# A two-layer graph transformer on one core: VectorE turns heads in pairs, and every engine's order is laid out anew

**Trace summary.** How to read it: one execution, slowest core, us unless ns; L and a number is a source line. 1 busy time by engine, 2 the same in 40 slices (tenths; PEclk the granted TensorE clock), 3 DMA queues, 4 the chain that set the end, 5 groups by cost and what they waited for, 6 DMA issues and landing times.

```text
span 1541.8 us, 43365 instructions
## 1 busy us (share of the span) xinstructions
PE 1461.1 (95%) x13312; PEld 1200.3 (78%) x13312; DVE 1294.2 (84%) x4614; ACT 1220.1 (79%) x3913; POOL 1278.9 (83%) x1674
## 2 busy tenths in 40 slices
PE   6999999999999999999999999999999999999985
PEld 5787787877887877887887877887887887888764
DVE  6788898888898888898898888888888888888882
ACT  6778878878887887887887788788788788788772
POOL 4888888888888888888888888888888888888883
PEclk9999999999999999999999999999999999999996
DMA  5544545645545545545545545546455555455453
GB/s 188 138 108 121 146 122 135 145 120 134 138 117 140 138 121 143 133 120 142 136 122 144 124 123 141 136 126 148 119 129 138 133 130 138 117 144 135 96 127 93
DMA packets 116391, 202.36 MB, mean 131 GB/s; under 512 B 30656, under 2 KB 83392, under 8 KB 116160
## 3 DMA queue, kind: packets, MB, share of 16 engines
q1 hardware_dynamic: 99840, 179.92, 47.8%
q10 hardware_dynamic: 16320, 19.66, 4.2%
HBM read 51.64 MB, written 13.63 MB: 42 GB/s over the span
## 4 chain that ended last, share of the span: by engine, by line
PE 66%; SPq 12%; DVE 11%; DMA 5%; issue 4%; ACT 2%; POOL 0%; DVEq 0%; POOLq 0%; ACTq 0%
PE misc_bank L700 21%; SPq L230 11%; PE misc_bank L731 11%; PE misc_bank L719 10%; PE score_bank L637 10%; PE values_bank L659 9%; DMA moved<-blocks 4%; DVE neg L530 4%; PE probT_bank L649 3%; DVE blocks L542 3%; ACT prob L410 2%; DVE values L514 2%; PE misc_bank L680 2%; DVE largest L550 1%; DVE rowsT_low L505 1%
## 5 line engine op out<-in xcount | busy, mean ns | idle before, releaser
L410 ACT ACTIVATE prob<-neg,guard 128x256 f32<-128x256 f32 x1536 | 762.6, 502 | 112.5 <-DVE guard L530 106.1
L530 DVE CUSTOM_DVE_ANT_0 neg<-score_bank,bias 128x256 f32<-128x256 f32 x1536 | 554.6, 416 | 46.0 <-PE score_bank L637 42.7
L315 POOL TENSOR_TENSOR half<-neg 128x256 f32<-128x256 f32 x768 | 546.6, 737 | 54.2 <-DVE guard L530 49.0
L542 DVE STREAM_TRANSPOSE blocks<-prob 128x512 f32<-128x512 f32 x512 | 327.0, 678 | 8.5 <-ACT prob L410 8.0
L410 ACT ACTIVATION_READ_ACCUMULATOR prob<-neg,guard 128x1 f32 x1536 | 295.2, 192 | 0.0
L322 POOL TENSOR_TENSOR half<-half 128x512 f32<-128x512 f32 x192 | 246.7, 1285 | 28.1 <-POOL half L315 0.9
L332 POOL TENSOR_TENSOR headsT_low<-headsT,headsT_high 128x512 fp32r<-128x512 f32 (+1 forms) x128 | 129.8, 1014 | 119.4 <-ACT headsT_high L450 119.0
L637 PE MATMUL score_bank<-qk 32*128 32x256 f32 x3072 | 221.5, 402 | 7.1 <-DVE guard L530 7.1
L637 PEld LDWEIGHTS score_bank<-qk 32*128 32x128 f32 x3072 | 139.7, 185 | 62.2 <-issue 49.5
L421 ACT ACTIVATE probT<-probT_bank 128x512 f32<-128x512 f32 x256 | 152.5, 596 | 39.9 <-PE probT_bank L649 39.9
L649 PE MATMUL probT_bank<-identity,prob 128*128 128x128 f32 x1024 | 158.5, 278 | 2.0 <-ACT probT L421 2.0
(11 more groups left out here) (89 smaller groups left out, 3619.8 us busy)
## 6 DMA issues: line engine op xcount, KB each, us to landing
moved<-blocks SPq DMA_DIRECT2D x1024, 128.0 KB, 2.4
sharesT<-share_dram SPq DMA_DIRECT2D x256, 96.0 KB, 2.4
out<-rows SPq DMA_DIRECT2D x32, 384.0 KB, 3.0
rows<-x ACTq DMA_DIRECT2D x30, 384.0 KB, 3.2
bias<-adj ACTq DMA_DIRECT2D x30, 256.0 KB, 2.9
share_dram<-share_rows SPq DMA_DIRECT2D x64, 16.0 KB
rows<-x SPq DMA_DIRECT2D x2, 384.0 KB, 6.4
neg<-w0q SPq DMA_DIRECT2D x1, 576.0 KB, 4.7
```

Of the source, the lines that this page charges most:

```text
L315: nc.gpsimd.tensor_tensor(half[:, step % GROUP, :, :], n[:, :, 0:N // 2], n[:, :, N // 2:N], ALU.add).then_inc(half_done, 1)
L410: nc.scalar.activation(prob[:, (u.k * HEADS + step) % PROB, q, :], neg[:, step % NEG, q, :], ACT.Exp, scale=-1.0, bias=guard[u.k % 2][:, s ...
L530: nc.vector.tensor_tensor_reduce(out=neg[:, step % NEG, q, :], in0=score_bank[step % GROUP][:, q * N:(q + 1) * N], in1=bias[u.t % GRAPHS][ ...
L542: nc.vector.transpose(blocks[:, :, step * n:(step + 1) * n].rearrange("p a (b i) -> p b a i", i=HEAD), prob[:, (u.k * HEADS + step) % PROB ...
```

**Old kernel.**

- time, median of 3 runs: 1541.04 us (1540.31 to 1543.13)
- the profiled execution: time / span: 1543.57 us / 1541.8 us
- TensorE busy: 1461.1 us, 95%
- VectorE busy: 1294.2 us, 84%
- ScalarE busy: 1220.1 us, 79%
- GpSimd busy: 1278.9 us, 83%
- mean granted TensorE clock: 0.988

**Computes.**

```python
h = relu(layernorm(x))
q, k, v = h @ Wq.T, h @ Wk.T, h @ Wv.T + bv              # 12 heads of 32 channels
s = einsum('bqhd,bkhd->bhqk', q, k) * 384**-0.5 + bias   # layer 0: adj + adj, layer 1: adj
s = where(any(s != 0, -1), s, -inf)                      # a row of zeros gets no attention
p = nan_to_num(softmax(s))
x = x + einsum('bhqk,bkhd->bqhd', p, v) @ Wo.T + bo
```

**Modification.** Stages turn one pair of heads instead of one head (PAIR = 2), and those who wait for turned heads count pairs. `find_share` is cut in two, with `make_share` as a stage between it and `turn_share`. The lists of all five engines (the DMA queue's among them) are replaced, with other roles; the number of instructions stays the same apart from the turns, of which there are half as many. The same eight heads are turned, and each stage uses the same bank as before.

```diff
+PAIR = 2
@@ sync: move_blocks
-                sync.wait_ge(blocks_done, u.count(MOVED, MOVED))
+                sync.wait_ge(blocks_done, u.count(MOVED // PAIR, MOVED // PAIR))
@@ sync: slot
-                    (spread_share, norm, 0), (move_blocks, ahead, 1), (move_blocks, ahead, 0),
-                    (move_blocks, ahead, 2), (move_blocks, ahead, 3), (store, norm, 0), (write_share, ahead, 0),
+                    (move_blocks, attend, 2), (move_blocks, attend, 0), (move_blocks, attend, 1),
+                    (move_blocks, attend, 3), (write_share, attend, 0), (spread_share, attend, 0),
+                    (store, output, 0),
@@ gpsimd: slot
-                    (add_rest, output, 2), (add_half, attend, 0), (add_half, attend, 1), (add_half, attend, 2),
-                    (add_half, attend, 3), (add_rest, attend, 0), (add_half, attend, 4), (add_half, attend, 5),
-                    (add_half, attend, 6), (add_output_bias, project, 0), (add_half, attend, 7),
-                    (add_rest, attend, 1), (heads_low, output, 0), (heads_low, output, 1), (add_half, attend, 8),
-                    (add_half, attend, 9), (invert_deviation, norm, 0), (add_half, attend, 10),
-                    (add_half, attend, 11),
+                    (add_half, attend, 2), (add_half, attend, 3), (add_rest, attend, 0), (add_half, attend, 4),
+                    (add_half, attend, 5), (add_half, attend, 6), (add_half, attend, 7), (add_rest, attend, 1),
+                    (heads_low, output, 0), (add_half, attend, 8), (add_half, attend, 9), (add_half, attend, 10),
+                    (add_half, attend, 11), (heads_low, output, 1), (invert_deviation, norm, 0),
+                    (add_rest, attend, 2), (add_half, project, 0), (add_half, project, 1),
+                    (add_output_bias, attend, 0),
@@ scalar: exps
-                    act.wait_ge(blocks_done, before.count(MOVED, of + 1))
+                    act.wait_ge(blocks_done, before.count(MOVED // PAIR, of // PAIR + 1))
@@ scalar: slot
-                    (exps, output, 10), (exps, output, 11), (normalise, project, 0), (normalise, project, 1),
-                    (exps, attend, 0), (copy_probT, output, 9), (rows_high, project, 0), (rows_high, project, 1),
-                    (exps, attend, 1), (copy_probT, output, 10), (load_bias, project, 0), (exps, attend, 2),
-                    (exps, attend, 3), (load_rows, norm, 0), (exps, attend, 4), (copy_qk, project, 0),
-                    (exps, attend, 5), (exps, attend, 6), (exps, attend, 7), (copy_qk, project, 1),
-                    (copy_qk, project, 2), (copy_probT, output, 11), (heads_high, output, 0), (exps, attend, 8),
-                    (heads_high, output, 1), (exps, attend, 9), (copy_probT, attend, 8),
+                    (exps, attend, 1), (rows_high, project, 1), (exps, attend, 2), (copy_probT, output, 10),
+                    (exps, attend, 3), (exps, attend, 4), (exps, attend, 5), (copy_qk, project, 0),
+                    (load_rows, norm, 0), (exps, attend, 6), (exps, attend, 7), (copy_probT, output, 11),
+                    (copy_qk, project, 1), (heads_high, output, 0), (copy_qk, project, 2), (exps, attend, 8),
+                    (exps, attend, 9), (load_bias, project, 0), (exps, attend, 10), (heads_high, output, 1),
+                    (exps, attend, 11), (copy_probT, attend, 8), (normalise, norm, 0), (normalise, norm, 1),
+                    (copy_probT, attend, 9), (exps, project, 0), (rows_high, norm, 0),
@@ vector: stages
-            def turn_blocks(u, step):
-                if step == 0:
+            def turn_blocks(u, pair):
+                if pair == 0:
                     for moves in blocks_moved:
                         dve.wait_ge(moves, u.before(1).count(16 * QUADS, 16 * QUADS))
-                dve.wait_ge(exp_done, u.count(2 * HEADS, 2 * step + 2))
-                n = TILES * TILES * HEAD
-                nc.vector.transpose(blocks[:, :, step * n:(step + 1) * n].rearrange("p a (b i) -> p b a i", i=HEAD),
-                                    prob[:, (u.k * HEADS + step) % PROB, :, :].rearrange("p q (k a i) -> p (q k) a i", k=TILES, a=QUADS)
+                dve.wait_ge(exp_done, u.count(2 * HEADS, 4 * pair + 4))
+                n = PAIR * TILES * TILES * HEAD
+                at = (u.k * HEADS + PAIR * pair) % PROB
+                nc.vector.transpose(blocks[:, :, pair * n:(pair + 1) * n].rearrange("p a (b i) -> p b a i", i=HEAD),
+                                    prob[:, at:at + PAIR, :, :].rearrange("p h q (k a i) -> p (h q k) a i", k=TILES, a=QUADS)
                                     ).then_inc(blocks_done, 1)
@@ vector: find_share, cut before its last instruction
+            def make_share(u, _):
                 dve.wait_ge(guard_done, u.count(2, 2))
@@ vector: slot
-                    (turn_blocks, attend, 6), (turn_blocks, attend, 7), (statistics, norm, 0),
-                    (scale_heads, output, 0), (negate_scores, attend, 8), (statistics, norm, 1),
-                    (negate_scores, attend, 9), (scale_heads, output, 1), (mean, norm, 0), (mean, norm, 1),
-                    (add_value_bias, project, 0), (add_value_bias, project, 1), (negate_scores, attend, 10),
-                    (negate_scores, attend, 11), (result, output, 0), (negate_scores, project, 0),
-                    (negate_scores, project, 1), (result, output, 1), (negate_scores, project, 2),
-                    (negate_scores, project, 3), (find_share, attend, 0), (rows_low, norm, 0), (rows_low, norm, 1),
-                    (turn_blocks, project, 0), (turn_share, attend, 0), (turn_blocks, project, 1),
-                    (turn_blocks, project, 2), (negate_scores, project, 4), (negate_scores, project, 5),
-                    (negate_scores, project, 6), (negate_scores, project, 7), (turn_blocks, project, 3),
-                    (turn_blocks, project, 4), (turn_blocks, project, 5),
+                    (scale_heads, late, 1), (add_value_bias, attend, 0), (add_value_bias, attend, 1),
+                    (negate_scores, attend, 0), (negate_scores, attend, 1), (negate_scores, attend, 2),
+                    (result, late, 0), (negate_scores, attend, 3), (find_share, output, 0), (make_share, output, 0),
+                    (turn_share, output, 0), (result, late, 1), (rows_low, project, 0), (turn_blocks, attend, 0),
+                    (rows_low, project, 1), (negate_scores, attend, 4), (negate_scores, attend, 5),
+                    (turn_blocks, attend, 1), (negate_scores, attend, 6), (negate_scores, attend, 7),
+                    (turn_blocks, attend, 2), (scale_heads, output, 0), (turn_blocks, attend, 3),
+                    (negate_scores, attend, 8), (negate_scores, attend, 9), (statistics, norm, 0),
+                    (negate_scores, attend, 10), (mean, norm, 0), (negate_scores, attend, 11), (statistics, norm, 1),
+                    (mean, norm, 1),
@@ tensor: slot
-                    (project_keys, project, 1), (project_queries, project, 2), (project_keys, project, 2),
-                    (scores, attend, 2), (project_v, project, 0), (weigh_values, output, 1), (project_v, project, 1),
-                    (transposes, attend, 8), (project_out, output, 0), (scores, project, 0),
-                    (project_out, output, 1), (transposes, attend, 9), (transpose_rows, norm, 0),
-                    (transpose_rows, norm, 1), (transposes, attend, 10), (weigh_values, attend, 0),
-                    (scores, project, 1), (project_queries, norm, 0), (transposes, attend, 11),
-                    (project_keys, norm, 0), (project_queries, norm, 1),
+                    (project_queries, attend, 0), (project_keys, attend, 0), (transposes, late, 11),
+                    (project_queries, attend, 1), (project_keys, attend, 1), (project_queries, attend, 2),
+                    (project_keys, attend, 2), (scores, output, 2), (weigh_values, late, 1), (project_v, attend, 0),
+                    (project_v, attend, 1), (scores, attend, 0), (transposes, output, 8), (project_out, late, 0),
+                    (transposes, output, 9), (transpose_rows, project, 0), (project_out, late, 1),
+                    (transposes, output, 10), (scores, attend, 1), (transpose_rows, project, 1),
+                    (weigh_values, output, 0),
```

**Forecast.** It took TensorE, 97% busy between 500 and 1000 us, to bound the kernel. Per unit -0.6 + 0.2 is -0.4 us, times 64 about -26 us, ends unchanged: 1515 us, range 1497 to 1556 us.

**Outcome.** The kernel now needs 1.1% less time.

The kernel takes 1524.99 us (median of 4 runs, 1523.32 to 1527.35), against 1542.09 us before in the same comparison: a ratio of 0.9889, 95% interval 0.9868 to 0.991, or about 17 us less. The span of the profiled execution fell from 1541.8 to 1521.5 us.

A forecast was written before the change was run, and what follows sets the result against it.

The forecast's parts named there:

- The value bias: TensorE's steady 0.57 us gap before the output projection, from VectorE's addition plus hand-over; scores and a transpose cover it, some 0.6 us a unit.
- Pairs lie off the path: VectorE's turns: eight of 678 ns, 5.4 us a unit, become perhaps 5.1 us as four; that alone lies off the path.
- New waits give back 0.2 us a unit: In the tighter new order, with uneven score intervals and a late last pair, new waits return 0.2 us a unit.
- The only slack that the prediction counted: Sixteen moves take about 13 us from turn to first weighting, leaving under 1 us before TensorE needs the moved blocks.
- its own two terms: Per unit: -0.6 us from covering the value bias addition, +0.2 us from new waits.
- No change at the ends: Start and end of the kernel, outside the 64 units' steady saving: no change in time.
- The strongest way to slower: Late turn makes TensorE wait for moved blocks, about 1 us a unit, 64 us against 38 won: about 1567 us; slower overall 0.26.

**Why the prediction was near in its total, and wrong about the pairs and the size of its terms.**

The main cause of the measured outcome is the order. The new orders alone, with heads still turned one by one, take 1517.15 us against 1546.22 (ratio 0.9817, 28 us of the 1542 us before). Turning them in pairs gives 0.7% back, about 11 us, and 17 us remain. In the profiles before and after, with pairs, 18.2 of the 20.3 us by which the span fell are busy time of TensorE and 2.1 us its idle time: one wait of every unit went, two came in its place, and the same matmuls in another order took less time.

**The value bias: the right wait, priced too high.** The prediction said that TensorE's steady gap was its wait for VectorE's addition of the value bias, since the output projection took the same bank right after the projection of values, and that scores and a transpose in between would cover it, for 0.6 us a unit or 38 us. In the old kernel, with the first output projection moved to the other bank and nothing else changed, the time fell by 1.26% (ratio 0.9874), 19 us. In the changed kernel no wait of TensorE ends with that addition. But 0.57 us, from which the 0.6 us came, is how long the addition takes. TensorE's transposes run during its first part, and TensorE was idle for it 23.2 us in the whole old kernel, 0.37 us a time (total us, times, longest us):

```profile
PE misc_bank L731 <- DVE values L514: 23.2, 62, 0.7
```

The prediction also put a unit at 22.9 us, where the count of matmuls gives 23.27; nothing in its sum hangs on that.

**Pairs lie off the path: wrong.** The prediction priced a pair as a small saving of VectorE's time that no one would notice. The saving is there: 1244 ns are 112 less than twice 678. But a pair starts later, when its second head is ready, and ends later, and the sixteen transfers to the first weighting start from its end. Pairs put into the old orders cost 0.84% (ratio 1.0084), and TensorE's wait for the moved blocks rose from 17.8 to 34.4 us. In the new orders, pairs instead of single turns raised it from 6.7 to 11.2 us, and the time from 0.9817 to 0.9889 of the old; these 4.5 us are less than half of the 11 us that the pairs cost there, and the rest is not placed. What the runs don't part is the later last turn from the later release of the buffers that the exponentials wait for.

The Trainium skill has the saving: "VectorE: DVE Perf Modes", in its section on the TRN2 errata, says that a large tile pays an instruction's fixed latency once and many small tiles pay it each time. The trace agrees, with the 112 ns above; what it cost elsewhere is not in that rule.

**New waits give back 0.2 us a unit: too small.** Two chains came in that stand in all units. TensorE waits 0.26 us a unit for the low part of the heads and 0.25 us for the normalised rows (5.7 and 5.6 us in 22 units), about 33 us over 64 units where 13 us were allowed, both at the end of a path of ten microseconds from the last scores over VectorE, ScalarE and GpSimd. The only slack that the prediction counted was that of the moved blocks. By its own two terms nothing would have been left of the gain, 23 us won against 33 us given back; the wait for the moved blocks fell besides, from 17.8 to 11.2 us. That the units still gained 14.1 us, where 26 us were forecast, comes mostly from a term that the sum did not have: TensorE's busy time, which fell from 22.61 to 22.37 us a unit between 500 and 1000 us. Part of it is that scores, a weighting and the two projections of values take 5.40 us in the new order and 5.62 us in the old, without a wait in either.

**No change at the ends: wrong.** From the last projection of values to the end are 46.7 us now and were 52.9 us. These 6.2 us were missing in the sum. They and the busy time made up for most of what the sum had too high, the wait won, and too low, the waits given back and the pairs. That 1515 us was forecast and 1525 came is in good part luck: the errors pulled in opposite directions.

**The strongest way to slower: the right loop, at the wrong size.** It was the moved blocks' loop, at a cost of 1 us a unit. In the changed kernel TensorE waits 0.19 us a unit there (4.1 us in 22 units). But the loop is one of two that bound further gains: with the statistics taken ahead of the last scores the two new waits almost went, the wait for the moved blocks rose to 14.5 us in 22 units, and the time stayed at 0.9904 of the old. With a quarter of the transfers left out as well the ratio fell to 0.9551; with the transfers left out alone it was 0.9798.

**What to carry to other kernels.**

Where every engine is at about 80% or more, as here, a removed wait can show the next loop of nearly the same length; before pricing a new order, add up each loop from one landing or one scores group to its next, and not only the gap that the old chain shows. Price a wait by the idle time of the engine that waits (0.37 us here) and not by the length of the instruction that ends it (0.57 us). One instruction for two items saves its fixed cost but starts when the second item is ready, so on a path to a transfer it can be dearer, as it was in both orders here. When a wait comes from a shared buffer, try another buffer before a new order: here one number brought as much as the whole change.

**What the runs showed of the hardware that was not expected.**

The issue of sixteen transfers is most of the thirteen microseconds from the last turn to the landing (784.16 to 796.92 us on the chain of the kernel before). Of the changed kernel's issues and landings (count, min/median/max ns; then us):

```profile
L231 SPq DMA_DIRECT2D moved<-blocks x1024: 513/591/2117, 41.8 to 1499.8; - x171
...
DMA to landing us min/median/max: 2.2/2.5/8.6
```

Sixteen times 0.591 us are 9.5 us in which SyncE's queue does nothing else, and single issues took up to 2.1 us. The Trainium skill's page "DMA: Bandwidth & Descriptors", in its rules for kernel authors, says that spreading transfers over several issuing engines brings no bandwidth and saves only the issuing engine's time. Here that time lies on the path from the turns to the weighting. Spreading was not tried, so no run here shows what it would bring, and leaving out a quarter of the transfers saved bytes as well as issues.
